# A gated recurrence with slot routing on eight cores: the side work of the chunk loop put into other chunks, and the loads at the start reordered

## The diff under test

The two tables get new numbers, and the three steps of NORM (statistics, scales, normalization) get a chunk of their own each. Before, scales and normalization lay 2 and 3 chunks after the first statistics for every phase.

| work | chunk before | chunk after |
|---|---|---|
| routing of phase p begins (p up to 11) | 10 + 6p | 12 + 6p |
| exponentials of phase p (p up to 11) | 14 + 6p | 16 + 6p |
| phase 2: statistics, scales, normalization | 11, 13, 14 | 9, 11, 12 |
| phases 3 to 9: statistics | 6q - 1 | 6q - 1 |
| phases 3 to 9: scales, normalization | 6q + 1, 6q + 2 | 6q + 2, 6q + 3 |
| phase 12: statistics, scales, normalization | 76, 78, 79 | 74, 78, 80 |

The pack of constants is loaded ahead of the first rows of x, the values from it are made between the two halves of the first statistics, the second block of gate weights waits for the second half of x, and one transpose near the end is issued a gate group later.

```diff
-ROUTE = [max(10 + 6 * p, 8 * (p - 2) + 2) for p in range(NPH)]
-NORM = {1: 3}
-NORM.update((q, max(11 + 6 * (q - 2), 8 * (q - 3) + 4)) for q in range(2, NPH))
+ROUTE = [max(12 + 6 * p, 8 * (p - 2) + 2) for p in range(NPH)]
+NORM = {1: (3, 5, 6), 2: (9, 11, 12)}
+NORM.update((q, (6 * q - 1, 6 * q + 2, 6 * q + 3)) for q in range(3, 11))
+NORM.update((q, (8 * q - 22, 8 * q - 18, 8 * q - 17)) for q in range(11, NPH))
+NORM[12] = (74, 78, 80)
...
+    sy.dma_start(out=t.cpack, in_=t.i_cpack).then_inc(sem["ld_const"], 16)
     load_x(0)
-    sy.dma_start(out=t.cpack, in_=t.i_cpack).then_inc(sem["ld_const"], 16)
     sy.wait_ge(sem["ld_wp1"], 16)
...
-            if NORM[q] + 3 == J:
+            if NORM[q][2] == J:
                 transpose_xn(q)
...
     for j in range(ND):
+        if j == 1:
+            gp.wait_ge(sem["ld_x1"], 16)
         if j >= 2:
             gp.wait_ge(sem[f"ld_wp{j - 2}"], 16)
...
-                    elif g == 20:
+                    elif g == 21:
                         st_snew_T()
...
         moments(0, 2 * h, 2 * h + 2)
-    constants()
+        if h == 0:
+            constants()
...
-                if NORM[q] == J:
+                if NORM[q][0] == J:
                     stats(q, 0)
                     stats(q, 1)
-                elif NORM[q] + 1 == J:
+                elif NORM[q][0] + 1 == J:
...
+    _load_tab(se, TAB_SIG)
+    se.wait_ge(sem["ld_const"], 16)
+    se.activation(t.invc, t.tau_b, AF.Abs).then_inc(sem["se_tau"], 1)
     _load_tab(se, TAB_LNEXP)
     for h in range(2):
         rstd(0, 2 * h, 2 * h + 2)
         normalize(0, 2 * h, 2 * h + 2)
     _load_tab(se, TAB_SIG)
-    se.wait_ge(sem["ld_const"], 16)
-    se.activation(t.invc, t.tau_b, AF.Abs).then_inc(sem["se_tau"], 1)
...
-            new_rstd = [q for q in NORM if NORM[q] + 2 == J]
+            new_rstd = [q for q in NORM if NORM[q][1] == J]
...
-                if NORM[q] + 3 == J:
+                if NORM[q][2] == J:
                     normalize(q, 0, TPT)
```

## What the kernel has to compute

```python
xn = layernorm(x)
# branch 1: a recurrence over time
w, k, u = xn @ Wp_w + bw, xn @ Wp_k + bk, xn @ Wu + bu
gate = sigmoid(w)
s = gate * (s * tanh(k) + u) + (1 - gate) * s      # step by step in time
y1 = ys @ Wo + bo
# branch 2: routing to 64 slots
h = gelu(concat(xn, slot_mean) @ w1 + b1)
logits = (h @ w2 + b2) / (abs(tau) + 0.1)
alpha = softmax over the top 8 of 64 logits
slot_input = alpha.T @ xn                          # summed over all rows
# GRU cell, attention among slots, layernorm  ->  slot_values
y2 = (alpha @ slot_values) @ wo + bo
out = x + y1 + y2
```

## The kernel as it stood

| | |
|---|---|
| time, median of 3 runs | 1157.62 us (1157.44 to 1157.64) |
| profiled execution: time | 1157.82 us |
| profiled execution: span of the slowest core | 1156.3 us |
| spans of the eight cores | 1151.9 to 1156.3 us |
| granted TensorE clock, mean of each core | 0.985 to 0.987 |
| TensorE (PE) busy | 1082.5 us, 94% |
| VectorE (DVE) busy | 641.9 us, 56% |
| ScalarE (ACT) busy | 452.5 us, 39% |
| ScalarE table loads | 92, 118.0 us |

### Profiler output for the unedited kernel

One profiled execution on the slowest core, in us unless ns is written; L12 is line 12 of the kernel. 1 busy time (PEld: TensorE's weight loads), 2 busy tenths in 40 slices (PEclk: granted clock), 3 DMA queues, 4 the chain that ended last, 5 costly groups with the idle time before them and its releaser, 6 DMA issues.

```text
span 1156.3 us, 15596 instructions; the slowest of 8 cores (1151.9 to 1156.3 us)
## 1 busy us (share of the span) xinstructions
PE 1082.5 (94%) x5401; PEld 485.3 (42%) x5509; DVE 641.9 (56%) x1130; ACT 452.5 (39%) x688; POOL 21.3 (2%) x41
## 2 busy tenths in 40 slices
PE   2999598898899899999999999999999999999997
PEld 1444243343344344444444444444444444444443
DVE  3676365664765755757565857666466523333223
ACT  3254455645735745555564535454225000000000
POOL 1110000000000000000000000001000000000000
PEclk9999799899999999999999999999999999999999
DMA  9980406525044444454505134375895699999995
GB/s 177 201 192 1 145 2 149 107 73 146 10 137 103 116 110 125 94 146 73 146 2 145 37 111 88 95 128 74 138 165 154 218 330 331 324 324 335 326 321 217
DMA packets 98423, 176.79 MB, mean 153 GB/s; under 512 B 62343, under 2 KB 66859, under 8 KB 92587
## 3 DMA queue, kind: packets, MB, share of 16 engines
q1 hardware_dynamic: 80907, 111.62, 34.1%
q0 software_dynamic: 8224, 30.63, 16.7%
q10 hardware_dynamic: 9216, 33.56, 7.1%
HBM read 143.49 MB, written 48.23 MB: 166 GB/s over the span
## 4 chain that ended last, share of the span: by engine, by line
PE 78%; ACT 9%; issue 4%; DVEq 4%; DVE 3%; DMA 1%; ACTq 1%; SPq 0%
PE ps L346 43%; PE ps L563 19%; PE ps L323 10%; ACT L19 3%; ACT sb_xn_tm L898 3%; PE ps L570 1%; DVEq L601 1%; PE ps L284 1%; DVE sb_cols L600 1%; ACT sb_g_sb L935 1%; DMA sb_x_sl<-x 1%; DVEq L647 1%; DVEq L679 1%; ACT sb_s_sb L938 1%; ACTq L896 1%
## 5 line engine op out<-in xcount | busy, mean ns | idle before, releaser
L346 PE MATMUL ps<-sb_xn_f,sb_wp 128*128 128x512 bf16 x3013 | 688.3, 383 | 39.2 <-ACT sb_g_sb L935 23.0
L346 PEld LDWEIGHTS ps<-sb_xn_f,sb_wp 128*128 128x128 bf16 x3072 | 299.3, 99 | 401.0 <-issue 56.7
L674 DVE SCALAR_TENSOR_TENSOR sb_a_sb<-sb_g_sb,sb_s_sb 128x512 f32<-128x512 f32 x128 | 88.6, 692 | 249.7 <-ACT sb_s_sb L938 245.9
L935 ACT ACTIVATE sb_g_sb<-ps,sb_cols 128x512 f32<-128x512 f32 x128 | 87.6, 684 | 215.1 <-PE ps L346 211.7
L869 DVE TENSOR_TENSOR sb_xo<-ps,sb_xo 128x1024 f32<-128x1024 f32 x64 | 75.4, 1219 | 168.9 <-PE ps L570 168.9
L684 DVE TENSOR_TENSOR_SCAN sb_ys<-sb_a_sb,sb_ys,sb_b_sb 128x512 bf16<-128x512 f32 x120 | 154.0, 1284 | 9.1 <-issue 0.2
L938 ACT ACTIVATE sb_s_sb<-ps,sb_cols 128x512 f32<-128x512 f32 x128 | 87.5, 684 | 116.2 <-PE ps L346 113.9
L563 PE MATMUL ps<-sb_Wo,sb_yo 128*128 128x512 bf16 x564 | 126.5, 379 | 0.8 <-issue 0.3
L323 PE MATMUL ps<-sb_xn_f,sb_w1t 128*128 128x512 bf16 x487 | 120.3, 385 | 1.3
L19 ACT ACT_TABLE_LOAD x92 | 118.0, 1283 | 2.7 <-PEq L1047 1.1
L677 DVE SCALAR_TENSOR_TENSOR sb_b_sb<-ps,sb_cols,sb_g_sb 128x512 f32<-128x512 f32 x128 | 95.7, 748 | 37.9 <-PE ps L346 37.8
(11 more groups left out here) (149 smaller groups left out, 281.8 us busy)
## 6 DMA issues: line engine op xcount, KB each, us to landing
sb_x_sl<-x SPq DMA_DIRECT2D x32, 1024.0 KB, 9.4
sb_xo<-x SPq DMA_DIRECT2D x32, 1024.0 KB, 32.0
out<-sb_xo ACTq DMA_DIRECT2D x64, 512.0 KB, 10.7
ys_out<-sb_ys SPq DMA_DIRECT2D x14, 1024.0 KB, 12.3
sb_yo<-ys_out SPq DMA_DIRECT2D x9, 1024.0 KB, 37.2
sb_wp<-wp_pk POOLq DMA_DIRECT2D x8, 768.0 KB, 12.1
sb_cw<-Whh_pk POOLq DMA_DIRECT2D x6, 1024.0 KB, 17.4
sb_ys<-ys_out SPq DMA_DIRECT2D x5, 1024.0 KB, 40.1
```

Source lines behind the costliest of these rows:

```text
L346: mm = pe.matmul(W[w_bank(g)], t.wp[:, j].rearrange("p (c k m) -> p c k m", c=3, k=ND)[:, c, k], t.xn_f[:, ph % 3, k, :], start=(k == 0), ...
L674: ve.scalar_tensor_tensor(t.a_sb, t.g_sb[:, j % 2, :], -2.0, t.s2_sb[:, j % 2, :], ALU.mult, ALU.mult)
L935: se.activation(t.g_sb[:, j % 2, :], W[w_bank(g)], AF.Sigmoid, bias=t.bpw[:, j:j + 1]).then_inc(sem["se_g"], 1)
```

## Measured

Change in run time: -4.4%.

| | before | after |
|---|---|---|
| time, median | 1157.63 us (1157.44 to 1157.84, 4 runs) | 1107.8 us (1107.09 to 1108.62, 4 runs) |
| ratio | 1 | 0.9562, 95% interval 0.9532 to 0.9592 |
| span of the slowest core, profiled | 1156.3 us | 1107.1 us |
| granted TensorE clock, mean of each core | 0.985 to 0.987 | 0.997 to 1.000 |
| TensorE (PE) busy | 1082.5 us, 94% | 1076.9 us, 97% |

The change is worth 49.8 us.

The account below looks back on a forecast made before the run. The prediction took TensorE to bound the kernel and summed its four terms (15, 21, 1.8 and 1.5 us) to 39 us, which gave 1118.5 us with a range of 1111 to 1128.

Parts of the forecast that it names:

- the waits for sigmoids: Gate matmuls in the routing turns: nine waits, 23.0 us in all; split over two chunks each fits, 21 us counted.
- Phase 2's late start: Gate matmuls wait 12.2 us for phase 2's transposed rows and the clock falls; normalizing two chunks sooner gives 15 us.
- The later transpose: At L410: issuing the transpose one gate group later should hide 1.8 of a 2.7 us wait.
- The start: First gate matmul about 4 us sooner, but the weight stream then holds phase 0; 1.5 us counted.
- The other side: GELU, then scales with two table loads: nine turns stall in two chunks, 23 us new waits, 1164 us; slower 0.02.

## Review

### Why the prediction was wrong

The measured time, 1107.8 us, lies below the forecast of 1118.5 us and below its range, which began at 1111. The direction and the mechanism were right: TensorE bounded the kernel, and the waits that were named went. The size was off by 10.7 us, nearly all of it in one term.

**The main cause of the gain** is that ScalarE no longer has exponentials (with two table loads) and a normalization of 4.63 us between the sigmoids of two chunks. Before, the first sigmoids of two chunks were 9.55 us apart in such a chunk, and TensorE stopped up to 3.74 us; now they are 5.89 and 4.93 us apart. The new chunk tables for the routing and for phases 3 to 15, alone, took the kernel from 1157.6 to 1126.5 us, 31.3 of the 49.8 us. Putting only the exponentials back beside the normalization in the changed kernel cost 22.3 us.

**The step that failed: the waits for sigmoids, forecast at 21 us.** The prediction counted 21 of the 23.0 us for which TensorE stood idle in nine waits, and nothing for what follows a wait. In the chunks where these waits lie (16 to 112) the kernel gained 30.7 us, by the mean of the eight cores. Idle time fell there by 21.0 us, the forecast number by another sum: 22.8 us of old waits less 1.8 of new ones. The other 9.7 us are time in which matmuls ran, and what was missing is the clock: behind the longer of these waits TensorE ran at 1.2 instead of 2.4 GHz for some microseconds, and eight matmuls took 3.57 us instead of 1.89. The prediction had priced this behind the one wait for phase 2, and not behind these nine. The mean granted clocks of the four stretches of 50 us concerned (0.93, 0.97, 0.97 and 0.97) leave out 8.0 us of full-clock time; the remaining 1.7 us stay open. The clock's share was also shown by itself: the kernel before, with matmuls whose results nobody reads put into five of the waits and nothing moved, became 7.5 us faster (ratio 0.9935, 0.9921 to 0.9950). The Trainium skill ("TensorE: Matmul & The Clock Gate", section "HAM oscillation — how this bites in real kernels") describes waits that repeat and throw the clock back each time, with a penalty of half the throttled time. This trace agrees on the price, and not on each time: on the slowest core one of the five waits of 3.39 us or more was not followed by a fall.

**Phase 2's late start, forecast at 15 us**, was right in mechanism and size. The traces show 14.1 us: 12.2 of wait and the half-clock matmuls behind it. Phase 2 normalized two chunks sooner alone, with the old routing, was worth 11.7 us, because GELU and scales then met in one chunk and brought 1.8 us of new waits.

**The later transpose, forecast at 1.8 us**, took the wait from 2.7 to 1.0 us, so 1.7; the traces show 2.4 us there on the mean of the cores. On the four cores where the clock also fell behind the old wait (on one, mean 0.79 in the 8 us around it) 3.1 us came back, on the others 1.6. It was not run alone.

**The start, forecast at 1.5 us**, gained 2.1 us in the traces. That the weight stream holds phase 0 was right in part: the first gate matmul, forecast to come about 4 us sooner, came 2.8 us sooner on the slowest core, then TensorE waited 1.3 us for weights that landed when they did before. The new start alone gained 1.4 us (0.3 to 2.5).

**The other side, new waits from GELU and scales in a row**, forecast at 1164 us if it came, did not come: no wait for a sigmoid is left on any core. A new wait came elsewhere. With the new tables the first gate matmul of phase 3 waits 1.5 to 2.6 us for its transposed rows on all eight cores, which it did not with the normalization of phases 3 to 9 alone one chunk later. The later normalization also frees the buffer of x later, and on the slowest core VectorE waited 51.0 us for x in place of 9.5 over the whole run, in slack for the most part: TensorE waited at most 1.1 us in a row behind it, on one core. When only that normalization was moved, TensorE waited 4.2 us behind such a wait on the slowest core and the kernel took 1134.4 us.

The parts measured alone, 1.4 us for the start, 11.7 for phase 2 and 31.3 for the tables, sum to 44.4 of 49.8. The rest is the transpose (2.4 by the traces) and some 3 us by which phase 2 gains more with the later routing or that the intervals leave open.

### What to carry to other kernels

Price a wait of TensorE with its echo: beside the idle time, take the granted clock of the stretch behind it from the profile, for every wait and not only for the longest. When two tables place side work in a loop, list by chunk what each engine in program order must do between two pieces of loop work, and compare its sum with the time of a chunk; exponentials and normalization each fit, and together did not. And a step moved later hands its result on later and frees its buffer later: look who waits for the result, which load waits for the buffer, and what stands behind the reader of that load. Where the profile names different engines for the same wait on different cores, look up in the kernel's code what the waiting instruction needs.

### What the runs showed of the hardware

Adding 60 matmuls whose results nobody reads made a kernel 7.5 us faster, since the granted clock stayed at 1.00 instead of 0.93 to 0.97. Waits of the same length were not all followed by a fall: in the kernel before, core 6 waited 3.39 us ahead of 181.13 us, and the next eight matmuls took 1.89 us; core 1 waited 3.39 us for the same sigmoid ahead of 178.18 us, and they took 2.44 us and the eight behind them 3.07. In the kernel after, the clock fell on core 3 behind 2.38 us of waiting and did not on core 2 behind 2.63. So one and the same wait can cost one core more than another.

A table load of ScalarE took 1283 ns on the mean of 95, and the sigmoid behind it started at once: a load at 199.15 us, the sigmoid at 200.44. The Trainium skill ("ScalarE: Activation LUTs", section "What ACT_TABLE_LOAD costs") gives the same 1283 ns and adds about 1380 ns of drain to every switch; here no such time shows, between the exponentials at 208.88 us and the next sigmoid at 211.26 us lies the one load and nothing else.
